# Two attentions in one pipeline of 16 batches, with keys and half of the state products on GpSimd

**Trace summary.** One profiled execution on the slowest core, in us unless ns is written; L12 is line 12 of the kernel. 1 busy time (PEld: TensorE's weight loads), 2 busy tenths in 40 slices (PEclk: granted clock), 3 DMA queues, 4 the chain that ended last, 5 costly groups with the idle time before them and its releaser, 6 DMA issues. The chain is left out here.

```text
span 1381.7 us, 18391 instructions
## 1 busy us (share of the span) xinstructions
PE 932.9 (68%) x6206; PEld 601.0 (43%) x6206; DVE 1012.6 (73%) x2568; ACT 623.9 (45%) x1349; POOL 131.1 (9%) x269
## 2 busy tenths in 40 slices
PE   5864766645886304245978748999887537868877
PEld 2532333322554104135965424666555224535644
DVE  5968998937564698986458666899787697957832
ACT  3746767641443405146125606556256303635622
POOL 0120000001000000000020120200201121120000
PEclk9975555556998656678999958999989758989967
DMA  5000000002355001011000000000000000000000
GB/s 201 1 1 0 1 1 1 1 0 92 83 116 128 20 0 64 6 58 61 4 1 1 1 1 0 1 1 1 1 1 2 0 0 1 1 1 1 2 0 15
DMA packets 26606, 30.11 MB, mean 22 GB/s; under 512 B 1169, under 2 KB 23057, under 8 KB 25490
## 3 DMA queue, kind: packets, MB, share of 16 engines
q1 hardware_dynamic: 26514, 28.95, 7.4%
HBM read 19.50 MB, written 9.44 MB: 21 GB/s over the span
## 5 line engine op out<-in xcount | busy, mean ns | idle before, releaser
L1845 DVE TENSOR_TENSOR_SCAN l2a_hs<-l2a_decay,l2a_b_ps 128x512 f32<-128x512 f32 x64 | 78.0, 1221 | 10.8 <-PE l2a_b_ps L1657 2.7
L1657 PEld LDWEIGHTS l2a_b_ps<-l2a_diag,l2a_uT 128*128 128x128 f32 x512 | 65.4, 195 | 36.3 <-issue 36.3
L1657 PE MATMUL l2a_b_ps<-l2a_diag,l2a_uT 128*128 128x128 f32 x512 | 70.6, 282 | 0.0
L2330 PE MATMUL l1w_mem_ps<-l1a_rows,l1w_post 128*128 128x64 f32 x16 | 4.6, 382 | 97.2 <-DVE l1a_rows L2472 97.2
L1665 PE MATMUL l2a_acc_ps<-l2a_hc,pack 128*128 128x512 f32 x128 | 65.7, 595 | 1.0 <-DVE l2a_hc L1854 1.0
L2445 DVE MATCH_REPLACE8 l1w_minus<-l1w_low,l1w_minus 128x129 f32<-128x129 f32 (+39 forms) x264 | 65.1, 296 | 0.0
L2358 ACT ACTIVATE l1w_score<-l1w_mix_ps 128x264 f32<-128x264 f32 (+7 forms) x29 | 12.0, 451 | 108.0 <-DVE l1a_rows L2472 92.3
L2439 DVE MAX8 l1w_low<-l1w_minus 128x8 f32<-128x129 f32 (+37 forms) x332 | 60.4, 289 | 0.4
L2320 PE MATMUL l1w_mix_ps<-l1a_rows,l1w_pre 128*128 128x264 f32 (+7 forms) x58 | 30.0, 687 | 42.3 <-DMA l1a_rows<-scores_dram 23.8
L1749 ACT ACTIVATE l2a_decay<-l2a_dt,pack 128x1016 f32<-128x1016 f32 x32 | 36.6, 1143 | 47.0 <-DVE l2a_hs L1845 47.0
L2330 PEld LDWEIGHTS l1w_mem_ps<-l1a_rows,l1w_post 128*128 128x128 f32 x16 | 4.0, 288 | 102.1 <-DVE l1a_rows L2472 100.9
(11 more groups left out here) (596 smaller groups left out, 2699.7 us busy)
## 6 DMA issues: line engine op xcount, KB each, us to landing
scores_dram<-l1p_dots SPq DMA_DIRECT2D x8, 924.0 KB, 7.1
l1a_rows<-scores_dram SPq DMA_DIRECT2D x5, 1056.0 KB, 4.7
l1a_rows<-scores_dram SPq DMA_DIRECT2D x24, 132.0 KB, 3.7
scores_dram<-l1p_dots SPq DMA_DIRECT2D x8, 132.0 KB, 3.5
pack<-in_pack SPq DMA_DIRECT2D x1, 761.5 KB, 9.5
pack<-in_pack SPq DMA_DIRECT2D x2, 321.5 KB, 6.9
pack<-in_pack SPq DMA_DIRECT2D x1, 612.0 KB, 11.5
pack<-in_pack SPq DMA_DIRECT2D x1, 576.0 KB, 10.5
```

The source lines that it names most:

```text
L1657: mm = nc.tensor.matmul(bx_ps(n)[:, j * S:(j + 1) * S], uT[:, c, b, :], diag[:, s % 2, b, :], start=True, stop=True)
L1845: nc.vector.tensor_tensor_scan(hs[:, n % 2, :], decay[:, k % 2, batches[half], :].rearrange("p b t -> p (b t)"), bx_ps(n), 0.0, ALU.mult, ...
```

**Timings so far.**

| what | value |
|---|---|
| time, median of 3 runs | 1382.27 us (1380.62 to 1384.27) |
| profiled execution: time / span | 1383.52 / 1381.7 us |
| mean granted TensorE clock | 0.785 |
| busy over the span: PE / DVE / ACT / POOL | 932.9 / 1012.6 / 623.9 / 131.1 us |
| scans of the state space, 900 to 930 us: PE / DVE / ACT / POOL | 30.00 / 27.89 / 18.21 / 0.00 us |
| first to last score maximum, layers 0 / 4 / 7 | 18.1 to 76.1 / 720.4 to 780.0 / 1001.8 to 1058.7 us |
| state space, ScalarE, mean of one: diagonal / decay | 389 / 1144 ns |

**Reference program.**

```python
# layer 10 (layer 9: K and V from x, q and k rotated, causal mask, no prefix)
Q = (x @ Wq + bq).reshape(b, s, H, dk).transpose(0, 2, 1, 3)
K = concat([prefix_k, heads(ctx @ Wk + bk)], axis=2)
V = concat([prefix_v, heads(ctx @ Wv + bv)], axis=2)
scores = where(full_mask == 0, -1e9, einsum('bhqd,bhkd->bhqk', Q, K) / sqrt(dk))
out = merge(softmax(scores) @ V) @ Wo + bo

# layer 6: 256 inner features, 16 states each
dA = exp(dt[..., None] * A); dB = dt[..., None] * Bm[..., None, :]
h = dA_t * h + dB_t * x_t[..., None]          # over 128 tokens
y_t = sum(h * C_t[:, None, :], axis=-1)       # over 16 states
y = (y + x_conv * Dp) * silu(gate)
return y @ out_w + out_b
```

**Change tried.**

`attention` takes a list of layers and treats their batches as one sequence; layers 9 and 10 are given together (16 batches), the others alone. From batch 2 on GpSimd spreads the keys, after ScalarE has copied them out of PSUM (after VectorE's four rotation products where keys are turned; GpSimd then also adds them). Prefix scores are formed and read one batch ahead, with two buffers. Half of the mask matmuls is issued an iteration earlier. The next layer's output bias is added where GpSimd stores x. In the state space, GpSimd multiplies half 1 of all states but the last by a copy of C that ScalarE makes, and adds up the products in SBUF; TensorE takes in that sum once per chunk. The gate's tanh and product are cut into four pieces.

```diff
-def attention(nc, cm, name, kv="x", bias=False, mask=None, project=True, rope=False, prefix=False, src="x",
-              distances=None):
+def attention(nc, cm, layers, project=True, src="x", distances=None):
+    T = B * len(layers)
+    spec = lambda b: layers[b // B]
...
+                def spread_keys(b):
+                    after(pool, scores_mm, 2 * (b - 1))
+                    if spec(b).rope:
+                        pool.wait_ge(qk_set, b + 1)
+                        after(pool, km_set, b - FIRST)
+                        pool.tensor_tensor(q[b % 2][:], turned[:, 0, :], turned[:, 1, :], ALU.add)
+                        pool.tensor_tensor(k_flat[:], turned[:, 2, :], turned[:, 3, :], ALU.add).then_inc(k_set, 1)
+                    pool.wait_ge(k_set, b - FIRST + 1)
+                    pool.tensor_tensor(km[b % 2][:], bcast_mid(k_flat[:], HH), bcast_last(cm.col("head4"), S),
+                                       ALU.mult).then_inc(km_set, 1)
+                for now in range(-1, T + 2):
+                    if inside(now - 2):
+                        ln.pool_store(pool, cm, now - 2, w(now - 2 + B, "bo") if now - 2 + B < T else None)
+                    if FIRST <= now + 2 < T and spec(now + 2).rope:
+                        spread_keys(now + 2)
+                    if FIRST <= now + 3 < T and not spec(now + 3).rope:
+                        spread_keys(now + 3)
...
                 def project_qk(b):
                     after(pe, qk_set, b)
+                    if b >= B:
+                        pe.wait_ge(ln.xT_set, b - B + 1)
...
+                def mask_scores(b, half):
+                    if spec(b).mask:
+                        after(pe, diff_set, 2 * b - 1 + half)
+                        for g in (2 * half, 2 * half + 1):
+                            nc.tensor.matmul(bank(g), cm.ident_bf[:], bcast_mid(cm.masks[spec(b).mask], HH), start=True, stop=False)
...
-                        score_prefix(now + 1)
+                    if inside(now + 2):
+                        score_prefix(now + 2)
...
+                    if inside(now + 2):
+                        mask_scores(now + 2, 0)
                     if inside(now):
                         weigh(now, 0)
...
+                def copy_k(b):
+                    act.wait_ge(qk_mm, b + 1)
+                    after(act, km_set, b - FIRST)
+                    if spec(b).bias:
+                        copied = nc.scalar.activation(k_flat[:], qk_ps[:, 1, :], ACT.Identity, bias=w(b, "bk"))
...
+                    if FIRST <= now + 3 < T and not spec(now + 3).rope:
+                        copy_k(now + 3)
...
                     if inside(now + 1):
-                        prefix_maximum(now + 1)
                         maximum(now + 1, 0)
...
                         divide(now - 1)
+                    if inside(now + 2):
+                        prefix_maximum(now + 2)
...
+        by_pool = [s < ST - 1 and half == 1 for s, c, half in units]
+        own = [by_pool[:n].count(by_pool[n]) for n in range(len(units))]
...
+                for n, (s, c, half) in enumerate(units):
+                    if by_pool[n]:
+                        pool.wait_ge(hs_set, n + 1)
+                        pool.wait_ge(c_copied, s + 1)
+                        pool.tensor_tensor(hc_pool if s else y_pool[c], hs_pool[own[n] % 2], c_pool[s % 2],
+                                           ALU.mult).then_inc(pool_weighed, 1)
+                        pool.wait_ge(pool_weighed, own[n] + 1)
+                        if s:
+                            pool.tensor_tensor(y_pool[c], y_pool[c], hc_pool, ALU.add).then_inc(pool_added, 1)
+                            pool.wait_ge(pool_added, own[n] + 1 - CH)
+                    if half == 1 and CH < s <= 3 * CH:
+                        at = s - CH - 1
+                        if c == CH - 1:
+                            finish_gate(at // 2, at % 2)
...
+                def gather_pool(c):
+                    pe.wait_ge(pool_added, CH * (ST - 2))
+                    nc.tensor.matmul(acc_ps[c][:, halves[1]], cm.ident, y_pool[c], start=False, stop=False)
...
-                        gather(n - 1)
+                        if not by_pool[n - 1]:
+                            gather(n - 1)
...
+                def copy_c(s):
+                    act.wait_ge(c_mm[1], s + 1)
+                    after(act, pool_weighed, CH * (s - 1))
+                    nc.scalar.activation(c_pool[s % 2], c_ps[:, halves[1]], ACT.Copy).then_inc(c_copied, 1)
...
-                    weigh(n)
+                    if not by_pool[n]:
+                        weigh(n)
...
-                attention(nc, cm, "l3a", bias=True, mask="causal", rope=True)
-            if layer == 10:
-                attention(nc, cm, "l3x", kv="ctx", bias=True, mask="ik0", prefix=True)
+                attention(nc, cm, [Plain("l3a", bias=True, mask="causal", rope=True),
+                                   Plain("l3x", kv="ctx", bias=True, mask="ik0", prefix=True)])
```

More of the change, by code:

```diff
@@ L1 @@
 from contextlib import ExitStack
+from dataclasses import dataclass
 import numpy as np
@@ L297, in _ @@
                     nc.scalar.activation(cm.xT[:, half, :], nT_ps[:, half, :], ACT.Copy).then_inc(xT_set, 1)
-def attention(nc, cm, name, kv="x", bias=False, mask=None, project=True, rope=False, prefix=False, src="x",
-              distances=None):
+@dataclass(frozen=True)
+class Plain:
+    name: str
+    kv: str = "x"
+    bias: bool = False
+    mask: str = None
+    rope: bool = False
+    prefix: bool = False
+def attention(nc, cm, layers, project=True, src="x", distances=None):
     xT = cm.xnT if src == "xn" else cm.xT
-    kvT = cm.ctxT if kv == "ctx" else xT
+    kvT = lambda b: (cm.ctxT if spec(b).kv == "ctx" else xT)[:, b % B, :]
     scale = DH ** -0.5
-    steps = 5 if prefix else 4
-    w = lambda n: cm.col(f"{name}_{n}")
-    with Scope(nc, name) as sc:
+    T = B * len(layers)
+    spec = lambda b: layers[b // B]
+    w = lambda b, n: cm.col(f"{spec(b).name}_{n}")
+    first_turn = [sum(5 if spec(n).prefix else 4 for n in range(b)) for b in range(T)]
+    first_max = [sum(4 if spec(n).prefix else 2 for n in range(b)) for b in range(T)]
+    shifted = [sum(spec(n).prefix for n in range(b)) for b in range(T + 1)]
+    any_rope, any_prefix = any(l.rope for l in layers), any(l.prefix for l in layers)
+    wp = lambda n: cm.col(f"{[l.name for l in layers if l.prefix][0]}_{n}")
+    with Scope(nc, "_".join(l.name for l in layers)) as sc:
         qk_bank, sums_bank, row_bank, turn_bank = (sc.ps(n, [128, 512]) for n in ("qk_ps", "sums_ps", "row_ps", "turn_ps"))
@@ L335, in attention @@
         ln = LayerNorm(sc)
[L336 to L339, removed]
+        k_flat = sc.sb("k_flat", [128, S])
+        k_set, km_set = sc.sem("k_set"), sc.sem("km_set")
+        if any_rope:
+            turned = sc.sb("turned", [128, 4, S])
+        if any_prefix:
             pre_ps = qk_bank[:, 2 * S:2 * S + H * PRE].rearrange("p (h m) -> p h m", m=PRE)
@@ L353, in attention, with need @@
                                 "sums_set", "sums_mm", "recip_set", "o_set", "oT_mm", "oT_set", "y_mm"))
-        if prefix:
+        if any_prefix:
             vown_set, pre_key_set, pre_value_set, pre_mm, pre_copied, pre_max, pre_diff, pre_set = (
                 sc.sem(n) for n in ("vown_set", "pre_key_set", "pre_value_set", "pre_mm", "pre_copied", "pre_max", "pre_diff", "pre_set"))
-        bias_mask = cm.masks[mask] if mask else None
-        inside = lambda b: 0 <= b < B
+        inside = lambda b: 0 <= b < T
+        FIRST = 2
         def turn(b, half, part):
[L362 to L366, removed]
+            if half and spec(b).prefix:
+                return first_turn[b] + 3 + part
+            return first_turn[b] + 2 * half + part
+        pre_turn = lambda b: first_turn[b] + 2
+        def need(eng):
+            for layer in layers:
+                cm.need(eng, layer.name)
         with nc.Block() as block:
@@ L376, in _ @@
                 if project:
[L377 to L382, removed]
+                    need(pool)
+                    pool.tensor_tensor(cm.x[:], cm.x[:], bcast_mid(w(0, "bo"), B), ALU.add).then_inc(skip_set, 1)
+                def spread_keys(b):
[15 more added lines that the diff above has]
+                        spread_keys(now + 3)
+                    if distances and inside(now - 2):
+                        distances.pool_step(pool, now - 2)
             @block.tensor
             def _(pe):
-                cm.need(pe, name)
-                if kv == "ctx":
+                need(pe)
+                if any(l.kv == "ctx" for l in layers):
                     pe.wait_ge(cm.ctx_loaded, 16)
@@ L391, in project_qk @@
                     after(pe, qk_set, b)
[L392 to L398, removed]
-                    mm.then_inc(qk_mm, 1)
+                    if any_prefix:
+                        after(pe, pre_copied, shifted[b])
+                    if b >= B:
```

(109 more changed lines are left out.)

181 lines of the change are left out of this document (99 added, 82 removed).

**Outcome.** Change in run time: -3.6%.

The changed kernel takes 1333.05 us (median of 4, 1330.51 to 1336.64), beside 1383.27 us for the kernel before in the same comparison: ratio 0.9637, 95% interval 0.9621 to 0.9654, so 50 us or 3.6% faster. The profiled execution took 1336.64 us with a span of 1334.8 us.

A forecast was written before the change was run, and what follows sets the result against it. The prediction took VectorE to bound every part the change touches, with TensorE close behind in attention. Savings of 15 (state space) + 6 (layer 9) + 8 (layer 10) + 17 (between them) + 6 (other attentions) = 52 us gave 1330 us, range 1312 to 1350.

The forecast's parts named there:

- State space: State-space scans: VectorE bounds them; 30 products of 0.665 us go, 20 us at most, other engines take some back: 15 us saved.
- Between the layers: Between layers 9 and 10: VectorE works 8.0 of 21.8 us; one pipeline leaves about 4 us between maxima: 17 us saved.
- Layer 9: Layer 9: VectorE loses key spreading and two sums, TensorE follows closely; 0.8 us for 6 to 8 batches: 6 us saved.
- Layers 0, 4 and 7: The three other attentions: VectorE loses 0.7 us a batch but soon meets TensorE and ScalarE; 2 us each, 6 us saved.
- Layer 10: Layer 10: scoring ahead removes VectorE's 9.0 us wait in five batches; TensorE keeps a batch near 9 us: 8 us saved.
- GpSimd running twice as long beside VectorE: State space: GpSimd's products double, 9.5 us a state instead of 7.8, costing 25 us; part of the slower case, chance 0.03.
- late keys: Attention: keys arriving late cost another 1 us in each of 40 batches; part of the slower case, 1422 us, chance 0.03.

**Why the forecast of 1330 us came out close, and which of its terms missed.**

The main cause of the 50 us is two stretches that had one engine in the way: the joint pipeline took away the drain and fill between layers 9 and 10 (27.1 to 8.6 us; with two pipelines again the kernel took 1353.7 us against 1333.05), and half of the state products went off VectorE, their gathers off TensorE (first to last scan 123.5 to 106.0 us; with the old state space the kernel took 1350.0 us). Together these are 36 us. By their ratios to the kernel before, the two undone kernels are 18.5 and 16 us slower than the changed one.

The total of 52 us came close partly by luck: against the forecast the state space gave 2.5 us more, the stretch between the layers 1.6 more, layer 9 1.2 less and layer 10 6.8 less. One term stood on a wrong cause and one on a wrong bound.

- **State space, forecast 15 us, measured 17.5.** The step was that VectorE bounds the scans, that 30 products of 0.665 us, 20 us, go, and that ScalarE and GpSimd take some back. It held: in the 123.5 us of scans before, the profile shows one wait of VectorE for TensorE, 2.7 us at the start, and a state went from 7.73 to 6.27 us, where the forecast had 7.8 (its own term, four times 1.22 + 0.665, makes 7.5) and 6.2. Of the 20 us, 2.5 did not arrive; three waits of VectorE behind GpSimd's gate pieces, 5.9 us in all, are enough to account for them, though no run isolated them. The forecast left out TensorE, which was busy 30.00 of 30 us there. In that trace the units (inputs and gather) follow each other on TensorE every 1.75 us where VectorE does not hold it up, and C takes 0.44 us a state. Four units and one C make an estimate of 7.4 us a state, just under the measured 7.73. So with TensorE still gathering every product, moving the products would by this estimate have gained about 0.3 us a state. The 30 gathers that TensorE no longer makes, as GpSimd adds up its own products, are then part of the cause; no run separates them from the products.
- **Between the layers, forecast 17 us, measured 18.6.** The step was that VectorE worked 8.0 of 21.8 us there and that about 4 us would be left. It held; 2.6 us were left. Of the 19.2 us that this stretch lost, 12.5 were idle time of VectorE, and 6.6 were work that now stands inside batches of the two layers.
- **Layer 9, forecast 6 us, measured 4.8.** The step was 0.8 us for each of 6 to 8 batches, with TensorE following closely. A steady batch gained more than was forecast, 1.23 us instead of 0.8, but only four of the seven distances between batches are steady; the first two together gained nothing. With all keys on VectorE a batch took 8.64 to 8.85 us, with late masks 7.84, now 7.66: the move gives about 1 us and the early masks 0.2. It pays here because VectorE's four rotation products already fill the time in which GpSimd forms the layer norm's inverse root, so the key work stood outside that time: from variance to scaling VectorE takes 2.41 us with the keys on it and 1.17 us in the changed kernel (lines below).
- **Layers 0, 4 and 7, forecast 6 us in all, measured 6.0, for another reason.** The forecast took it from 0.7 us of key spreading per batch, met soon by other engines. With the keys back on VectorE in these layers their pace did not change (7.36, 7.51, 7.36 us). With the masks late it was that of before (7.61 and 7.84 us; layer 7, without a mask, 7.37). So the early half of the masks gave the pace, about 3.6 us over the second to seventh distances of layers 0 and 4, and the keys nothing. The rest lies mostly in the first distance of each (9.5 to 7.9 and 9.8 to 9.3 us), which was 7.4 and 8.8 us in layer 0 and 8.0 and 8.3 us in layer 4 of two kernels with the same code there, so it can't be credited to the change. The sum was right by accident.
- **Layer 10, forecast 8 us, measured 1.2: the step that failed.** It was "Scoring ahead removes that wait, but TensorE's own work keeps a batch near 9 us". The wait went, and the batch stayed at 9.67 us. TensorE was named rightly as the follower, but it was already the bound: the 10.0 us a batch of the forecast came from dividing a window of 50.0 us by five, where it holds 5.2 batches, and five of the seven distances before are 9.66 to 9.67 us. The 9.0 us of waits were misread too: 3.7 and 2.3 us of them belong to the first two batches, and a steady batch has 0.99. That wait for the prefix scores was the slack of an engine waiting for the true bound. With layer 10's keys back on VectorE, forming q, k and v of this layer twice on TensorE raised a batch from 9.67 to 10.11 us. In a steady batch TensorE itself waits only 0.23 and 0.56 us, for ScalarE's copies, before and after the change; no run tried to remove these.

The lines of layer 10 before that this rests on: VectorE's wait in a steady batch, and TensorE's transposes, 1245 to 1295 us, with the time in which it waited ahead of them (the longer waits for `probT` stand in the first batches).

```profile
1278.07 0.33 DVE L635 COPY l3x_pre<-l3x_qk_ps 128x160 f32<-128x160 f32 x1 [0.99 <-PE l3x_qk_ps L419]
```

```profile
L425 PE MATMUL l3x_turn_ps<-pack,l3x_prob 128*128 128x128 f32 x80 | 12.6, 280 | 3.4 <-ACT l3x_ppreT L530 2.8
L433 PE MATMUL l3x_turn_ps<-pack,l3x_ppre 128*80 128x128 f32 x10 | 1.9, 275 | 1.8 <-ACT l3x_probT L523 1.8
```

Why the keys' move gave nothing in layers without rotation is seen in layer 7. VectorE's and GpSimd's timeline before, from the variance to the scaling (start us, us):

```profile
1039.72 0.18 DVE L172 BATCH_NORM_AGGREGATE l2x_ln_mv<-l2x_ln_stats 128x2 f32<-128x6 f32 x1
1039.83 0.35 DVE L622 TENSOR_SCALAR l2x_q<-l2x_qk_ps,pack 128x128 f32<-128x128 f32 x1
...
1040.09 0.74 DVE L623 SCALAR_TENSOR_TENSOR l2x_km<-l2x_qk_ps,pack 128x512 f32<-128x512 f32 x1
1040.26 0.55 POOL L81 TENSOR_TENSOR l2x_ln_rstd<-l2x_ln_rstd,pack 128x1 f32<-128x1 f32 x1
1040.84 0.35 DVE L178 TENSOR_SCALAR l2x_ln_xn<-l2x_ln_r,l2x_ln_mv,l2x_ln_rstd 128x128 f32<-128x128 f32 x1
```

The same stretch in the changed kernel:

```profile
1024.23 0.18 DVE L173 BATCH_NORM_AGGREGATE l2x_ln_mv<-l2x_ln_stats 128x2 f32<-128x6 f32 x1
1024.36 0.35 DVE L686 TENSOR_SCALAR l2x_q<-l2x_qk_ps,pack 128x128 f32<-128x128 f32 x1
...
1024.76 0.55 POOL L82 TENSOR_TENSOR l2x_ln_rstd<-l2x_ln_rstd,pack 128x1 f32<-128x1 f32 x1
1025.34 0.35 DVE L179 TENSOR_SCALAR l2x_ln_xn<-l2x_ln_r,l2x_ln_mv,l2x_ln_rstd 128x128 f32<-128x128 f32 x1 [0.63 <-POOL l2x_ln_rstd L82]
```

From variance to scaling it is 1.12 us before and 1.11 after. The 0.74 us of key work lay in a round trip to GpSimd that VectorE makes in any case, and became a wait of 0.63 us. In layer 9 the same two instructions stand further apart while the key work is VectorE's. First with all keys and rotation sums on VectorE, then the changed kernel:

```profile
1159.18 0.18 DVE L173 BATCH_NORM_AGGREGATE l3a_l3x_ln_mv<-l3a_l3x_ln_stats 128x2 f32<-128x6 f32 x1
...
1160.98 0.69 DVE L681 TENSOR_TENSOR l3a_l3x_km<-l3a_l3x_k_flat,pack 128x512 f32<-128x512 f32 x1
1161.59 0.34 DVE L179 TENSOR_SCALAR l3a_l3x_ln_xn<-l3a_l3x_ln_r,l3a_l3x_ln_mv,l3a_l3x_ln_rstd 128x128 f32<-128x128 f32 x1
```

```profile
1161.03 0.18 DVE L173 BATCH_NORM_AGGREGATE l3a_l3x_ln_mv<-l3a_l3x_ln_stats 128x2 f32<-128x6 f32 x1
...
1162.20 0.34 DVE L179 TENSOR_SCALAR l3a_l3x_ln_xn<-l3a_l3x_ln_r,l3a_l3x_ln_mv,l3a_l3x_ln_rstd 128x128 f32<-128x128 f32 x1
```

Of the two dangers named beforehand, GpSimd running twice as long beside VectorE did not come: its products took 1.27 us where 1.2 had been taken. Nor did late keys: layers 0, 4 and 7 have the same pace with the keys on either engine.

**What to carry to other kernels.**

Take an engine's work off only where the timeline shows that work on the path of a steady iteration: here 0.74 us inside a fixed 1.1 us round trip was worth nothing, and the same kind of work outside it about 1 us a batch. Before counting a wait as gain, look at the distance between iterations in steady pace and ask whether the engine that ends the wait is itself full. Joining two pipelines can give more than the busiest engine's idle time in the drain and fill between them: here 18.6 us, with VectorE idle for 13.7 of the 21.8 us. When work moves off the engine that sets the pace, add up the next engine's work for the same iteration too: in the scans before, TensorE's was by estimate only about 0.3 us a state below the pace.

**What the runs showed of the hardware.**

- VectorE's prefix difference, two inputs of 128x160 in SBUF, took 1.07 us where it started 0.14 us behind GpSimd's key product, and ended 0.17 us behind it; in the last two batches, beside which no key product runs, and with that product on VectorE it took 0.31 us. In the changed kernel's timeline:

```profile
1228.46 1.04 POOL L416 TENSOR_TENSOR l3a_l3x_km<-l3a_l3x_k_flat,pack 128x512 f32<-128x512 f32 x1 [6.00 <-ACT l3a_l3x_k_flat L624]
1228.60 1.07 DVE L741 TENSOR_TENSOR l3a_l3x_ppre<-l3a_l3x_pre,l3a_l3x_mx 128x160 f32<-128x160 f32 x1
```

  The Trainium skill, "SBUF — State Buffer", section "Who interferes with whom", says that a VectorE instruction with two SBUF inputs contends with a GpSimd instruction that reads SBUF, calls the ports that the two share an exclusive lock, and says that the order of issue decides who blocks. This trace agrees: the later instruction was the one that took longer, and it ended behind the other. VectorE's scans and products of the state space, each with one SBUF and one PSUM input, kept their times beside GpSimd's products (scan 1221 before and 1196 to 1211 ns after, product 665 and 670 ns), and the same section says that a VectorE instruction with at most one SBUF input, outside the 2-port modes, does not contend with GpSimd. As TensorE sets layer 10's pace, the 0.76 us a batch cost nothing there: it is 9.67 us with and without.
- The granted TensorE clock was 0.76 in the stretch between the two pipelines of the kernel that parts the layers again, where TensorE was busy 12.97 of 21.16 us. It was 0.84 in that stretch of the kernel before (12.59 of 21.78 us), and 1.00 in the 2.61 us of the joint pipeline, all of which TensorE was busy.
